# DLRM tower: far pairs of layer 1 stacked into one matmul of 96 rows, and the first fold of a group on GpSimd

### What does this kernel compute?

```python
z   = einsum('bhd,bmd->bhmd', e, e).reshape(b, 32*32, d)
c1  = relu(einsum('bpd,pn->bnd', z, filter_0))        # 128 outputs
z   = einsum('bhd,bmd->bhmd', e, c1).reshape(b, 32*128, d)
c2  = relu(einsum('bpd,pn->bnd', z, filter_1))        # 128 outputs
h   = concat([concat([c1, c2], 1).sum(-1), dense_ctx], 1)
y   = relu(relu(h @ W_top1 + b_top1) @ W_top2 + b_top2) @ W_top3
```

### Which lines change?

The far pairs are laid out like a chunk: their 16 pairs in 32 rows, 512 columns wide, three times over in 96 rows. GpSimd multiplies the 96 rows; ScalarE rounds all of them to fp32r; VectorE overwrites the third 32 rows with what the rounding left. The weight is stacked in the same way (high, low, high), so one fp32r matmul of 96 rows takes the place of the four fp32 ones; it moves from slot 30 to slot 2 of the next period. The first fold of `run` moves from VectorE at slot 5 to GpSimd in block 1 (the fold of the last group stays on VectorE).

```diff
-M_SLOT = [14, 21, 28, 30, 4]
+M_SLOT = [14, 21, 28, 2, 4]
+FAR_HI_SLOT, FAR_LO_SLOT = 24, 27
+HALVING_BLOCK = 1
...
-        z_far = sb("z_far", [P, 2, P])
+        z_far = sb("z_far", [P, 2, COLS])
+        z_far_3 = sb("z_far_3", [P, COLS], F32R)
-        w0_sum = sb("w0_sum", [P, FULL + STEPS, N1])
+        w0_sum = sb("w0_sum", [P, FULL + 1, N1])
+        w0_far_3 = sb("w0_far_3", [P, N1], F32R)
...
-                    outer, columns = ([P, STEPS], P) if ORDER[k] == FULL else ([COLS, SHIFTS], COLS)
-                    there = bass.AP(rows.tensor, rows.offset + shift * COLS, [outer, fields, [1, columns]])
+                    outer = [0, 3] if ORDER[k] == FULL else [COLS, SHIFTS]
+                    there = bass.AP(rows.tensor, rows.offset + shift * COLS, [outer, fields, [1, COLS]])
...
+            def halve_runs(g):
+                runs = run[:, g % 2, :, :, :]
+                pool.wait_ge(added, (g + 1) * STEPS * ACC_OPS)
+                pool.tensor_tensor(runs[:, :, 0:2, :], runs[:, :, 0:2, :], runs[:, :, 2:4, :], ALU.add)\
+                    .then_inc(runs_halved, 1)
...
-                pool.tensor_tensor(z_far[:, par, :], xt[:, par, :], z_far[:, par, :], ALU.mult).then_inc(z_far_ready, 1)
+                pool.tensor_tensor(z_far[0:FAR_ROWS, par, :], x_here[0:FAR_ROWS, par, :], z_far[0:FAR_ROWS, par, :],
+                                   ALU.mult).then_inc(z_far_ready, 1)
...
+                    if g >= 1 and c == HALVING_BLOCK:
+                        halve_runs(g - 1)
...
+            def far_high(g):
+                act.wait_ge(z_far_ready, g + 1)
+                if g:
+                    act.wait_ge(chunk_done, (g - 1) * CHUNKS + ORDER.index(FULL) + 1)
+                act.activation(z_far_3[0:FAR_ROWS, :], z_far[0:FAR_ROWS, g % 2, :], ACT.Copy).then_inc(z_far_hi_ready, 1)
...
+                    if s == FAR_HI_SLOT and g + 2 < GROUPS:
+                        far_high(g + 2)
...
+            def far_low(g):
+
+                dve.wait_ge(z_far_hi_ready, g + 1)
+                rows = slice(2 * FIELDS, 3 * FIELDS)
+                dve.tensor_tensor(z_far_3[rows, :], z_far[rows, g % 2, :], z_far_3[rows, :].bitcast(F32), ALU.subtract)\
+                    .then_inc(z_far_lo_ready, 1)
...
+                    if s == FAR_LO_SLOT and g + 2 < GROUPS:
+                        far_low(g + 2)
...
-                    for stage in range(3):
+                    for stage in range(1, 3):
                         if s == JOIN_SLOT[stage] and g >= 1:
                             join(g - 1, stage)
...
-                    pe.wait_ge(z_far_ready, g + 1)
-                    for c in range(STEPS):
-                        last = pe.matmul(c_ps[:, c * P:(c + 1) * P], w0_sum[:, FULL + c, :], z_far[:, g % 2, :],
-                                         start=False, stop=False)
+                    pe.wait_ge(z_far_lo_ready, g + 1)
+                    last = pe.matmul(c_ps[:, :], w0_far_3[0:FAR_ROWS, :], z_far_3[0:FAR_ROWS, :], start=False, stop=False)
```

More of the change, by code:

```diff
@@ L29 @@
 SHIFTS = P // FIELDS
+FAR_ROWS = 3 * FIELDS
 SPLIT = [k for k in range(CHUNKS) if ORDER[k] != FULL]
@@ L94, in dlrm_tower @@
         z = sb("z", [P, 2, FULL, COLS])
-        z_far = sb("z_far", [P, 2, P])
+        z_far = sb("z_far", [P, 2, COLS])
+        z_far_3 = sb("z_far_3", [P, COLS], F32R)
         in_hi_a = sb("in_hi_a", [P, 2, HALF], F32R)
         in_lo_a = sb("in_lo_a", [P, 2, HALF], F32R)
-        w0_sb = z[:, 1, :, :].rearrange("p a (b n) -> p (a b) n", n=N1).rearrange("p (w c) n -> p w c n", w=2)
-        w0_sum = sb("w0_sum", [P, FULL + STEPS, N1])
+        w0_sb = z[:, 1, :, :].rearrange("p a (b n) -> p (a b) n", n=N1)\
+            .rearrange("p (w c) n -> p w c n", w=2)[:, :, 0:FULL + 1, :]
+        w0_sum = sb("w0_sum", [P, FULL + 1, N1])
+        w0_far_3 = sb("w0_far_3", [P, N1], F32R)
         w1_hi = sb("w1_hi", [P, FIELDS * N2], F32R)
@@ L165, in dlrm_tower @@
         z_far_ready = sem("z_far_ready")
+        z_far_hi_ready = sem("z_far_hi_ready")
+        z_far_lo_ready = sem("z_far_lo_ready")
+        w0_far_hi_ready = sem("w0_far_hi_ready")
+        w0_far_ready = sem("w0_far_ready")
         chunk_done = sem("chunk_done")
@@ L207, in chunk @@
         def chunk(par, k):
-            return z_far[:, par, :] if ORDER[k] == FULL else z[:, par, ORDER[k], :]
+            return z_far[0:FAR_ROWS, par, :] if ORDER[k] == FULL else z[:, par, ORDER[k], :]
         def scalar_of(step, slot, j):
@@ L245, in _ @@
                          w0_b[P:ZCOLS, :].rearrange("(c p) n -> p c n", p=P)).then_inc(w0_in, 16)
-            for c in range(STEPS):
-                rows = slice(c * FIELDS, c * FIELDS + PAIRS - ZCOLS)
-                sp.dma_start(w0_sb[rows, 0, FULL + c, :], w0_a[ZCOLS:PAIRS, :]).then_inc(w0_in, 16)
-                sp.dma_start(w0_sb[rows, 1, FULL + c, :], w0_b[ZCOLS:PAIRS, :]).then_inc(w0_in, 16)
+            for part in range(3):
+                rows = slice(part * FIELDS, part * FIELDS + PAIRS - ZCOLS)
+                sp.dma_start(w0_sb[rows, 0, FULL, :], w0_a[ZCOLS:PAIRS, :]).then_inc(w0_in, 16)
+                sp.dma_start(w0_sb[rows, 1, FULL, :], w0_b[ZCOLS:PAIRS, :]).then_inc(w0_in, 16)
             sp.dma_start(w1_sb.rearrange("p (h n) -> p h n", n=N2),
@@ L403, in period @@
                         copy_xt(g + 3)
+            act.wait_ge(w0_summed, 1)
+            act.activation(w0_far_3[0:FAR_ROWS, :], w0_sum[0:FAR_ROWS, FULL, :], ACT.Copy).then_inc(w0_far_hi_ready, 1)
             act.wait_ge(w1_in, 16)
@@ L419, in _ @@
             copy_xt(1)
+            far_high(0)
             relu_high(0)
@@ L486, in join @@
                     dve.wait_ge(added, (g + 1) * STEPS * ACC_OPS)
+                    dve.wait_ge(runs_halved, g)
                     dve.tensor_tensor(runs[:, :, 0:2, :], runs[:, :, 0:2, :], runs[:, :, 2:4, :], ALU.add)\
@@ L550, in _ @@
             dve.memset(dense_3[:, :, :, :], 0.0).then_inc(dense_3_zeroed, 1)
-            dve.wait_ge(w0_in, (3 + 2 * STEPS) * 16)
+            dve.wait_ge(w0_in, (3 + 2 * 3) * 16)
             dve.tensor_tensor(w0_sum[:, :, :], w0_sb[:, 0, :, :], w0_sb[:, 1, :, :], ALU.add).then_inc(w0_summed, 1)
+            dve.wait_ge(w0_far_hi_ready, 1)
+            low_rows = slice(FIELDS, 2 * FIELDS)
+            dve.tensor_tensor(w0_far_3[low_rows, :], w0_sum[low_rows, FULL, :], w0_far_3[low_rows, :].bitcast(F32),
+                              ALU.subtract).then_inc(w0_far_ready, 1)
             dve.wait_ge(dense_3_zeroed, 1)
@@ L572, in _ @@
             last.then_inc(w1_ready, 1)
+            far_low(0)
             relu_low(0)
@@ L669, in _ @@
             pe.wait_ge(w0_summed, 1)
+            pe.wait_ge(w0_far_ready, 1)
             for k in range(CHUNKS):
```

### What does the profiler show before the change?

How to read it: one execution, slowest core, us unless ns; L and a number is a source line. 1 busy time by engine, 2 the same in 40 slices (tenths; PEclk the granted TensorE clock), 3 DMA queues, 4 the chain that set the end, 5 groups by cost and what they waited for, 6 DMA issues and landing times.

```text
span 1835.1 us, 27795 instructions
## 1 busy us (share of the span) xinstructions
PE 1746.3 (95%) x7360; PEld 1333.9 (73%) x7360; DVE 1554.8 (85%) x3939; ACT 1475.1 (80%) x5298; POOL 1265.6 (69%) x1094
## 2 busy tenths in 40 slices
PE   0599999999999999999999999999999999999987
PEld 0277777777777777777777777777777777777765
DVE  2089988999889998999889998999988898888895
ACT  1288888888888888888888888888888888888873
POOL 7388866887578866878668875788668876655630
PEclk9999999999999999999999999999999999999999
DMA  4222211211121121122112111211111221111100
GB/s 99 74 67 66 65 53 57 69 57 53 64 67 50 61 68 56 53 68 64 53 58 68 59 51 64 68 52 59 68 55 57 63 67 55 51 64 61 39 1 0
DMA packets 81680, 106.48 MB, mean 58 GB/s; under 512 B 8929, under 2 KB 39233, under 8 KB 81522
## 3 DMA queue, kind: packets, MB, share of 16 engines
q1 hardware_dynamic: 73330, 100.50, 15.6%
q0 software_dynamic: 8192, 4.21, 2.3%
HBM read 96.29 MB, written 8.39 MB: 57 GB/s over the span
## 4 chain that ended last, share of the span: by engine, by line
PE 88%; DVE 4%; issue 4%; POOL 2%; DMA 1%; SPq 1%; ACT 0%; DVEq 0%; POOLq 0%
PE g_ps L629 24%; PE g_ps L631 24%; PE g_ps L630 24%; PE c_ps L614 12%; PE c_ps L609 3%; DVE run L473 2%; POOL emb L274 2%; DVE run L481 1%; DMA x_rows<-xt 1%; DMA z<-x_rows 0%; PE xt_ps L600 0%; SPq L237 0%; DVE z L510 0%; PE g_ps L705 0%; PE g_ps L706 0%
## 5 line engine op out<-in xcount | busy, mean ns | idle before, releaser
L365 ACT ACTIVATE scaled<-g_ps,emb 128x128 f32<-128x128 f32 x3072 | 886.2, 411 | 96.3 <-PE g_ps L631 94.3
L629 PE MATMUL g_ps<-w_hi,p_hi 128*128 128x512 f32 x2048 | 917.8, 448 | 10.2 <-DVE run L473 5.4
L631 PE MATMUL g_ps<-w_hi,p_lo 128*128 128x512 f32 x2048 | 803.0, 392 | 0.0
L630 PE MATMUL g_ps<-w_lo,p_hi 128*128 128x512 f32 x2048 | 802.3, 392 | 0.0
L374 ACT ACTIVATE g_ps<-g_ps,emb 128x128 f32<-128x128 f32 x2048 | 589.1, 379 | 171.1 <-PE g_ps L631 170.4
L473 DVE SCALAR_TENSOR_TENSOR run<-g_ps,emb,run 128x128 f32<-128x128 f32 x2048 | 576.0, 344 | 82.0 <-PE g_ps L631 48.6
L288 POOL TENSOR_TENSOR scaled<-scaled 128x512 f32<-128x512 f32 x256 | 334.6, 1307 | 308.2 <-ACT scaled L365 301.2
L629 PEld LDWEIGHTS g_ps<-w_hi,p_hi 128*128 128x128 f32 x2048 | 385.4, 188 | 166.0 <-issue 60.5
L630 PEld LDWEIGHTS g_ps<-w_lo,p_hi 128*128 128x128 f32 x2048 | 385.8, 188 | 127.5 <-issue 60.1
L631 PEld LDWEIGHTS g_ps<-w_hi,p_lo 128*128 128x128 f32 x2048 | 384.9, 188 | 84.0
L481 DVE TENSOR_TENSOR run<-g_ps,run 128x512 f32<-128x512 f32 x512 | 352.2, 688 | 90.7 <-ACT g_ps L374 68.5
(11 more groups left out here) (79 smaller groups left out, 389.9 us busy)
## 6 DMA issues: line engine op xcount, KB each, us to landing
z<-x_rows SPq DMA_DIRECT2D x256, 256.0 KB
x_here<-x_rows SPq DMA_DIRECT2D x64, 256.0 KB
x_rows<-xt SPq DMA_DIRECT2D x128, 64.0 KB
emb<-tbl,ids_sb POOLq DMA_INDIRECT x256
z_far<-x_rows SPq DMA_DIRECT2D x64, 64.0 KB
z<-W_top SPq DMA_DIRECT2D x2, 512.0 KB, 5.8
z<-w_a SPq DMA_DIRECT2D x1, 256.0 KB
z<-w_b SPq DMA_DIRECT2D x1, 192.0 KB
```

Of the source, the lines that this page charges most:

```text
L365: last = act.activation(scaled[:, step % SCALED_BUFS, (at * HPB + j) * N2:(at * HPB + j + 1) * N2], ring(step, slot)[:, j * N2:(j + 1) * N ...
L629: pe.matmul(to, hi, w_hi, start=True, stop=False)
L630: pe.matmul(to, hi, w_lo, start=False, stop=False)
L631: pe.matmul(to, lo, w_hi, start=False, stop=True).then_inc(ready, 1)
```

### How fast was the old version?

| | |
|---|---|
| time, median of 3 runs | 1837.24 us (1836.0 to 1838.41) |
| profiled execution: its own time | 1836.85 us |
| profiled execution: span | 1835.1 us, 27795 instructions |
| TensorE matmul, busy | 1746.3 us (95%) |
| VectorE, busy | 1554.8 us (85%) |
| ScalarE, busy | 1475.1 us (80%) |
| GpSimd, busy | 1265.6 us (69%) |
| granted TensorE clock, mean | 0.995 of full |
| chain that ended last | TensorE 88%, VectorE 4%, issue 4%, GpSimd 2% |
| far matmuls (L609) on that chain | 3% |
| chunk matmuls (L614) on that chain | 12% |
| first fold (L487, VectorE), 1024 columns | 64 times, 1702 ns each |
| second fold (L491, VectorE), 512 columns | 64 times, 1424 ns each |
| relu and subtract (L447, VectorE), 512 columns | 64 times, 676 ns each |

### Faster or slower?

Slower: a run takes 0.53% more time than it did.

The kernel after takes 1848.44 us (median of 5 runs, 1846.55 to 1849.42), the kernel before 1838.41 us in the same comparison (1836.0 to 1840.4). The ratio is 1.0053, 95% interval 1.0038 to 1.0067: slower by half a per cent, where 1805 us was forecast.

What follows compares the result with a forecast made beforehand. TensorE was taken to bound the kernel where the change acts. 1837 us - 43 saved on TensorE + 10 for GpSimd in lookup periods + 1 for the start = 1805 us, 8 times in 10 between 1793 and 1821.

Steps and rivals of the forecast that it cites:

- The saving on TensorE: Far block on TensorE: four matmuls cost 0.90 us, one stacked matmul 0.23; saves 0.67 us a period, 43 us in 64.
- The durations of the added instructions: GpSimd far product 1.29 us (from 0.46), fold 2.4; VectorE subtraction about 1 us, ScalarE copy about 0.5.
- It has 25.2 us of work in a period of 25.7 ... about full: GpSimd during table lookups: 22.0 us busy a period plus 3.2 added, before small gaps; about full in five of eight periods.
- The charge of 0.3 us for each lookup period: Allowance for GpSimd delaying ScalarE's slot-24 wait, with six banks of TensorE buffer: 0.3 us in each of 35 periods, 10 us.
- the 1 us for a longer start: Start chain grows by some 1 to 2 us for the split; 1 us enters the sum.
- The way to the other side: GpSimd's lag reaches ScalarE at slot 24, then the ring: 1.5 us in 35 periods, 1847 us; slower had chance 0.06.
- VectorE loses the 1.7 us fold: On VectorE: the 1.7 us fold leaves and a subtraction of about 1 us arrives; no term in the sum.
- neither VectorE nor ScalarE becomes the limit: VectorE swaps a 1.7 us fold for about 1 us, ScalarE gains about 0.5 us; neither was to become the limit.

### Why was the prediction wrong?

The main cause of the outcome: where GpSimd also issues the next tile's lookups, five periods of eight in seven of the eight tiles, the change makes it need about 28 us a period, and TensorE needs 25.8 us. GpSimd becomes the limit there, and a tile takes 9.0 us more than at TensorE's pace. The kernel before already lost 2.7 us in such a tile, so the rise is 6.3 us a tile, more than the 5.1 us that the change saves on TensorE. With the lookups of six tiles left out, the changed kernel took 1796.34 us instead of 1848.44: 52 us, 8.7 us a tile. The kernel before gained only 13.4 us by the same cut (1836.85 to 1823.5 us).

- **The saving on TensorE, 0.67 us a period, 43 us in all: right.** The sequence around the far block went from 1.36 to 0.70 us, and every period of the last tile, which has no lookups, from 26.4 to 25.8 us: 0.64 us, 41 us in all.
- **The durations of the added instructions: right for GpSimd.** 1.32 us for the far product (1.29 forecast) and 2.40 us for the fold (2.4). ScalarE's copy took 0.64 us (0.5) and VectorE's subtraction 0.81 us (1).
- **"It has 25.2 us of work in a period of 25.7 ... about full": this step failed.** It took the busy share of a stretch, 22.9 of 27.5 us, and added the new durations. A period inside the lookups, in which GpSimd waited for nobody, held 25.85 us of busy time and lasted 27.68 us. 0.65 us of the miss is busy time: some instructions of 1.29 us took 1.6 to 1.8 us, where they met one of VectorE (see the last section). 1.8 us are the gaps that I named "small" and did not add: 0.14 to 0.15 us around most lookups, 0.3 us between two of them, 0.14 us between the two adds of which the second needs the first. The four periods of a tile in which GpSimd waited for nobody and fell behind averaged 28.1 us: it was not about full but 9% over.
- **The charge of 0.3 us for each lookup period, 10 us on top of the kernel before: this is the term that was mis-sized.** Over the whole run the time rose by 10.0 us although TensorE saved 41 us, so 51 us, 1.5 us for each of the 35 periods, stand where 10 us were charged (the 1 us for a longer start included). In the tiles from the second to the sixth the loss against TensorE's pace was 9.0 us: GpSimd ran over by 11.7 us in the five lookup periods and caught up 2.7 us in the other three. The kernel before lost 2.7 us there, so the sum for such a tile is 9.0 - 2.7 - 5.1 (eight times the saving of 0.64 us) = +1.2 us. The first and the seventh tile rose by 5.1 and 5.3 us, and the last, without lookups, fell by 4.5 us.
- **The way to the other side, GpSimd's lag reaching ScalarE at slot 24 for 1.5 us in each of 35 periods, 1847 us: this is what happened, and slower had a chance of 0.06 only.** The prediction gives no working for its 1.5 us, so that it met the measured 1.5 us is luck in the size. Its path was named rightly: ScalarE waits 74.3 us in 1200 for the far product at slot 24. But this wait is where the lag shows, and not the cause: with it moved six slots later the kernel still took 1834.37 us, and TensorE waited 24.2 us for the chunk products instead.
- **"VectorE loses the 1.7 us fold", put at nothing in the sum: a gain was left out.** Moving the fold alone took the kernel from 1837.44 to 1824.82 us, so VectorE's fold at slot 5 did cost time before. Since the kernel before without most lookups runs at TensorE's pace, 211.3 us a tile, with its fold on VectorE, it is the fold together with the lookups that cost it; by which path was not tried. GpSimd was not the limit there: it waited about 3 us or more for ScalarE in each lookup period. VectorE's 3939 instructions took 1554.8 us with all lookups and 1497.0 us with most of them left out. That neither VectorE nor ScalarE becomes the limit held: the limit in the lookups is GpSimd.
- **The two parts together.** The stacked matmul alone gave -36.1 us, the moved fold alone -12.6 us; both gave +10.0 us. With one of the two, GpSimd's lag in the lookup periods (26.5 and 27.4 us on average) nearly fits into the slack of its results; with both, 28.1 us, it does not. With the fold put back on VectorE in lookup periods only, the kernel took 1803.97 us.

### What carries over to other kernels?

Before work is moved to an engine, take its load in its fullest stretch, not over the span: here an engine 81% busy over the span needed 9% more than TensorE's period for four periods in a row. Count that load as the time from one instruction's start to the next where the engine waits for nobody, since the gaps between instructions take the engine's time and are not in its busy share (1.8 us of 27.7 here). Two changes that each gain alone can lose together when both draw on the same engine's spare time, so each is timed alone before both are taken.

### What did the runs show of the hardware?

GpSimd's instructions fill more time than they are reported to be busy. The timeline of GpSimd in the kernel after, in a lookup period:

```profile
1008.87 0.98 POOL L284 DMA_INDIRECT emb<-tbl,ids_sb  x1
1009.88 1.31 POOL L292 TENSOR_TENSOR scaled<-scaled 128x512 f32<-128x512 f32 x1
1011.33 1.29 POOL L298 TENSOR_TENSOR scaled<-scaled 128x512 f32<-128x512 f32 x1
1012.58 1.29 POOL L311 TENSOR_TENSOR z<-x_here,z 128x512 f32<-128x512 f32 x1
1014.03 0.98 POOL L284 DMA_INDIRECT emb<-tbl,ids_sb  x1 [0.15 <-issue]
1015.32 0.95 POOL L284 DMA_INDIRECT emb<-tbl,ids_sb  x1 [0.30 <-issue]
1016.27 1.30 POOL L292 TENSOR_TENSOR scaled<-scaled 128x512 f32<-128x512 f32 x1
```

Independent 512-column operations (L298, L311) start 1.25 us apart, though each is reported as 1.29 long; the second of two dependent ones (L292, L298) starts 1.45 us after the first; two lookups in a row take 2.24 us up to the next start, with a gap of 0.15 us before them. The Trainium skill ("Perfetto Trace Analysis", section "GPSIMD Engine Instruction") says to time GpSimd by the spacing of starts and not by the reported duration. This case's trace agrees: 27.68 us against 25.85.

VectorE's second fold reads two operands from SBUF. Its durations in the kernel after, in ns (shortest, median, longest), beside an add with one operand in PSUM:

```profile
L518 DVE TENSOR_TENSOR run<-g_ps,run x512: 675/692/694, 94.1 to 1810.2; 128x512 f32<-128x512 f32 x171
L530 DVE TENSOR_TENSOR run<-run x64: 680/1472/1907, 136.0 to 1816.9; 128x512 f32<-128x512 f32 x64
```

Both have 512 columns. The one with an operand in PSUM never takes longer than 0.69 us; the other takes between 0.68 and 1.91 us. The timeline tells the short ones from the long ones. One fold that meets a GpSimd add, and one that meets only a lookup:

```profile
919.68 1.30 POOL L292 TENSOR_TENSOR scaled<-scaled 128x512 f32<-128x512 f32 x1
919.76 1.76 DVE L530 TENSOR_TENSOR run<-run 128x512 f32<-128x512 f32 x1
...
1024.06 0.94 POOL L284 DMA_INDIRECT emb<-tbl,ids_sb  x1 [0.30 <-issue]
1024.34 0.68 DVE L530 TENSOR_TENSOR run<-run 128x512 f32<-128x512 f32 x1
```

Over the whole trace, 53 of the 64 folds start while a tensor operation of GpSimd runs, and 51 of them end 0.54 to 0.61 us after that operation ends; of the 11 others, which start beside a lookup or an idle GpSimd, ten take 0.68 or 0.69 us. VectorE's far subtraction (L479) does the same: 43 start while a GpSimd operation runs, and all of them end 0.54 to 0.57 us after it. GpSimd pays too: of its 768 operations of 128 rows by 512 columns, the some 200 that overlap a VectorE instruction with two SBUF operands average 1.48 us, the others 1.30 us. The Trainium skill ("SBUF — State Buffer", section "SBUF: two separate sides") states that a VectorE instruction with two SBUF inputs and a GpSimd operation that reads SBUF take their shared ports as an exclusive lock for a whole instruction. The trace agrees, with these durations. This is part of the 0.65 us by which GpSimd's busy time in a lookup period was larger than forecast, but not the main loss: with few lookups and all folds on GpSimd the kernel was back at TensorE's pace.
